# One run of scores for all four head groups instead of two runs for two each

### What does this kernel compute?

```python
x = x + pooling(x, W1, b1, v, type_ids)          # softmax of tanh(x W1 + b1) v under a mask, times x, / count
Q, K, V = x Wq.T + bq, x Wk.T + bk, x Wv.T + bv  # 16 heads of 8
x = x + (softmax(Q K.T / sqrt(8) + bias) V) Wo.T + bo   # dense or sparse by row
x = x + relu(x wi.T + low-rank) wo.T + low-rank         # expert by row, 512 hidden
h = gelu(x fc1.T + b)
x = x + concat(h fc2.T + b, h experts_w[indices].T + be)  # 96 shared outputs, 32 by expert
```

### What does the change do?

`scores` now issues the products of all four head groups in one run, cycling through the four row groups, into four banks (pS0, pS1, pA0, pA1). It stands where the first run stood, but ahead of group 2 of `final`; groups 2 and 3 of `final` now follow each other, and the second run between two hidden chunks is gone. The scorer's product for the next block goes to bank pB0 instead of pA1, with waits of its own. Block 0 keeps its two runs under the name `first_scores`. VectorE reads head group g from bank g.

```diff
-        pS = [pS0, pS1]
+        pS, SC = [pS0, pS1], [pS0, pS1, pA0, pA1]
...
-            def scorer_out(i):
+            def scorer_out(i, ps=pB0):
 
                 at(pe, th_sb, i + 1)
-                at(pe, q_sb, i)
-                mm(pA1[:, 0:P], vblk[:, :], th[:, :], start=True, stop=True).then_inc(s_ps, 1)
+                if ps is pB0:
+                    at(pe, low_sb, 2 * (i - 2) + 1)
+                    at(pe, x3n_sb, i - 2)
+                mm(ps[:, 0:P], vblk[:, :], th[:, :], start=True, stop=True).then_inc(s_ps, 1)
...
             def pooling(i):
...
                 at(pe, k_sb, i)
+                at(pe, sc_sb, G * i)
...
-            def scores(i, pair):
+            def scores(i):
+
+                at(pe, q_sb, i + 1)
+                at(pe, k_sb, i + 1)
+                at(pe, g_sb, FC * (i - 1))
+                at(pe, sc_sb, HG * i)
+                pe.sem_inc(sc_begun, 1)
+                last = [None] * HG
+                for g in range(G):
+                    for q in range(Q4):
+                        row = slice(P * g + S * q, P * g + S * q + S)
+                        for hg in range(HG):
+                            k = slice(S * hg, S * hg + S)
+                            last[hg] = mm(by_head(SC[hg])[S * q:S * q + S, :, g, :], qT[k, row], kb[k, :, row],
+                                          start=True, stop=True)
+                for hg in range(HG):
+                    last[hg].then_inc(sc_ps, 1)
+
+            def first_scores(i, pair):
...
                 if c == 2:
 
                     at(pe, x3n_sb, i - 1 if isinstance(i, int) and i == NBLK - 1 else i)
+                    if not (isinstance(i, int) and i >= NBLK - 2):
+                        at(pe, l0_step, L0_STEPS * (i + 2) + 1)
...
                 if next_block:
                     scorer_out(n + 1)
+                scores(n)
                 if last is not None:
                     final(last, 2)
-                scores(n, 0)
-                if last is not None:
                     final(last, 3)
                 values(n)
                 if last is None:
                     pe.wait_ge(w_low, 3)
                 hidden(n - 1, 0)
                 hidden_expert(n - 1, 0)
-                scores(n, 1)
                 hidden(n - 1, 1)
...
-            def score_max(i, g):
+            def score_max(i, g, banks=SC):
...
-                    pS[g % 2][:, :].rearrange("p (h t) -> p h t", h=H4), SCALE,
+                    banks[g][:, :].rearrange("p (h t) -> p h t", h=H4), SCALE,
```

More of the change, by code:

```diff
@@ L701, in scores @@
                     at(pe, k_sb, i + 1)
-                    at(pe, g_sb, FC * (i - 1))
                 at(pe, sc_sb, HG * i + 2 * pair)
@@ L914, in _ @@
             pe.wait_ge(vblk_sb, 1 + Q4)
-            scorer_out(0)
+            scorer_out(0, pA1)
             keep_busy(12, pS0, x2p[0])
@@ L926, in _ @@
             keep_busy(3, pS0, x2p[0])
-            scores(0, 0)
+            first_scores(0, 0)
             keep_busy(3, pA0, x2p[0])
@@ L931, in _ @@
             keep_busy(4, pA0, x2p[0])
-            scores(0, 1)
+            first_scores(0, 1)
             keep_busy(3, pA0, x2p[0])
@@ L941, in _ @@
             pe.wait_ge(aT_sb, 1)
-            scorer_out(1)
+            scorer_out(1, pA1)
             base_out(0, 2)
@@ L1108, in prepare_biases, with pool_weights @@
                 assert PREP_VEC[0] == P_FBIAS
-            def pool_weights(i, part):
+            def pool_weights(i, part, ps=pB0):
                 n = L0_STEPS * i
@@ L1115, in pool_weights @@
                     stt(l0s[:, :, :], masked[:, bass.ds(G * i, G), :], NEG,
-                        pA1[:, 0:P].rearrange("p (g l) -> p g l", g=G), ALU.mult, ALU.add).then_inc(l0_step, 1)
+                        ps[:, 0:P].rearrange("p (g l) -> p g l", g=G), ALU.mult, ALU.add).then_inc(l0_step, 1)
                     at(dve, l0_step, n + 1)
@@ L1240, in _ @@
             prepare_pooling()
-            pool_weights(0, 0)
+            pool_weights(0, 0, pA1)
             pool_weights(0, 1)
@@ L1248, in _ @@
             prepare_bias()
-            score_max(0, 0)
-            score_max(0, 1)
+            score_max(0, 0, 2 * pS)
+            score_max(0, 1, 2 * pS)
             prepare_product(W_O, pB1, 1)
@@ L1253, in _ @@
             turn(0, 0)
-            score_max(0, 2)
+            score_max(0, 2, 2 * pS)
             prepare_product(W_I, pB0, 3)
@@ L1258, in _ @@
             turn(0, 1)
-            score_max(0, 3)
-            pool_weights(1, 0)
+            score_max(0, 3, 2 * pS)
+            pool_weights(1, 0, pA1)
             turn(0, 2)
```

### What does the profiler show before the change?

One profiled execution on the slowest core, in us unless ns is written; L12 is line 12 of the kernel. 1 busy time (PEld: TensorE's weight loads), 2 busy tenths in 40 slices (PEclk: granted clock), 3 DMA queues, 4 the chain that ended last, 5 costly groups with the idle time before them and its releaser, 6 DMA issues.

```text
span 260.7 us, 12683 instructions
## 1 busy us (share of the span) xinstructions
PE 248.1 (95%) x4866; PEld 184.0 (71%) x4866; DVE 186.5 (72%) x349; ACT 137.7 (53%) x253; POOL 120.2 (46%) x242
## 2 busy tenths in 40 slices
PE   7899999888999999999999999999999999988994
PEld 5575556666687867787777768686878587857983
DVE  4879877874878877888878787878787878562031
ACT  3075563374628745673748382757196437542250
POOL 5867513454516452554445443536154436455330
PEclk9999999999999999999999999999999999999999
DMA  6979304640355216530554045603554541165011
GB/s 184 381 236 266 83 3 162 237 173 5 100 212 204 100 24 238 204 140 0 211 208 184 0 164 204 236 0 121 201 203 177 215 174 43 57 230 205 3 43 43
DMA packets 27326, 38.27 MB, mean 147 GB/s; under 512 B 10769, under 2 KB 11537, under 8 KB 27170
## 3 DMA queue, kind: packets, MB, share of 16 engines
q1 hardware_dynamic: 26578, 36.99, 39.7%
q10 hardware_dynamic: 720, 0.89, 1.3%
HBM read 10.60 MB, written 2.10 MB: 49 GB/s over the span
## 4 chain that ended last, share of the span: by engine, by line
PE 84%; DVE 8%; ACT 3%; issue 2%; DMA 2%; POOL 0%; ACTq 0%; DVEq 0%; POOLq 0%
PE pB L783 12%; PE pB L866 9%; PE pB L736 7%; PE pB L740 6%; PE pooled L711 6%; PE pB L737 6%; PE pooled L679 5%; PE pV L726 4%; PE pV L691 3%; PE pooled L673 3%; PE pV L732 2%; PE pooled L640 2%; PE pB L818 2%; DMA cols_s<-cols_dram 2%; PE pB L843 1%
## 5 line engine op out<-in xcount | busy, mean ns | idle before, releaser
L403 POOL COPY rw<-e3t_s 128x128 f32 x128 | 38.6, 302 | 55.1 <-issue 51.2
L382 POOL TENSOR_TENSOR sc<-sc,rmax 128x512 f32<-128x512 f32 x32 | 33.6, 1051 | 49.8 <-DVE rmax L1164 49.8
L783 PE MATMUL pB<-rwo,hid 128*32 128x128 f32 x1024 | 33.6, 275 | 1.2 <-issue 1.2
L507 ACT ACTIVATE ex<-sc 128x512 f32<-128x512 f32 x32 | 20.2, 630 | 27.2 <-POOL sc L382 26.7
L783 PEld LDWEIGHTS pB<-rwo,hid 128*32 128x32 f32 x1024 | 26.6, 109 | 5.1 <-issue 4.0
L1159 DVE SCALAR_TENSOR_TENSOR sc<-pooled,bias 128x512 f32<-128x512 f32 x32 | 21.7, 678 | 11.3 <-PE pooled L711 9.7
L413 POOL COPY rwo<-weff 128x512 f32 x32 | 21.9, 688 | 14.2 <-issue 5.6
L1170 DVE STREAM_TRANSPOSE pt<-ex 128x512 f32<-128x512 f32 x32 | 22.4, 701 | 7.2 <-ACT ex L507 7.1
L511 ACT ACTIVATE hid<-pB 128x512 f32<-128x512 f32 x32 | 18.3, 595 | 14.8 <-PE pB L740 14.6
L866 PE MATMUL pB<-rw,hT 128*32 128x128 f32 x768 | 24.4, 274 | 0.0
L1164 DVE TENSOR_REDUCE rmax<-sc 128x16 f32<-128x512 f32 x32 | 22.0, 686 | 1.1
(11 more groups left out here) (181 smaller groups left out, 521.7 us busy)
## 6 DMA issues: line engine op xcount, KB each, us to landing
rwo<-weff SPq DMA_DIRECT2D x96, 256.0 KB, 2.3
rw<-fc2t_dram SPq DMA_DIRECT2D x4, 768.0 KB, 12.3
xT<-xt_dram SPq DMA_DIRECT2D x7, 256.0 KB, 2.6
xN<-xn_dram SPq DMA_DIRECT2D x7, 256.0 KB, 2.9
out_dram<-o_s SPq DMA_DIRECT2D x7, 256.0 KB, 2.3
e3t_s<-e3t_dram SPq DMA_DIRECT2D x1, 1024.0 KB, 10.6
rwo<-ffn_w_dram SPq DMA_DIRECT2D x1, 896.0 KB, 6.3
rwo<-ffn_w_dram SPq DMA_DIRECT2D x1, 512.0 KB, 11.3
```

Of the source, the lines that this page charges most:

```text
L382: pool.tensor_tensor(sc[:, g % 2, :, :], sc[:, g % 2, :, :], rmax[:, g % 2, :].unsqueeze(2).to_broadcast([P, H, S]), ALU.subtract).then_in ...
L403: pool.tensor_copy(rw[:, r, :, SHARED:D], e3t_s[:, bass.ds(e, 1), :, :].rearrange("p o c n -> p (o c) n"))\
L783: last = mm(pB2[S * q:S * q + S, P * g:P * g + P], hid[:, c, tok], rwo[:, Q4 * g + q, c, :], start=(c == 0), stop=(c == FC - 1))
```

### How long did it take before?

| quantity | value |
| --- | --- |
| median of 3 executions | 261.66 us (261.25 to 266.24) |
| the profiled execution, its own time | 262.47 us |
| span of its trace | 260.7 us |
| TensorE products busy (PE) | 248.1 us, 95% |
| VectorE busy (DVE) | 186.5 us, 72% |
| ScalarE busy (ACT) | 137.7 us, 53% |
| GpSimd busy (POOL) | 120.2 us, 46% |
| TensorE's share of the chain that ended last | 84% |
| scores products, line 711, 1024 records | 18.4 us busy in union, 268 ns median each |

### Did it help?

Run time went up by 1.2%.

The changed kernel takes 264.98 us, the median of four executions (263.83 to 265.32), against 261.54 us for the kernel before: the ratio is 1.0124 with a 95% interval of 1.0100 to 1.0149. It is slower by 1.2%, or 3.4 us from median to median, where 6.7 us less were forecast. The profiled execution took 265.32 us, its trace spans 263.5 us.

A forecast was written before the change was run, and what follows sets the result against it. TensorE was taken to bound the kernel. Savings of 0.8, 0.27 and 0.2 us (1.27) less a 0.15 us wait left 1.1 us a step; six steps gave 261.7 - 6.7 = 255.0 us, range 251.5 to 259.5.

The forecast's parts named there:

- the steps that were to gain 1.1 us each: Middle and last steps: 1.27 us saved on TensorE less 0.15 us for a wait; six steps give 6.7 us.
- time taken off TensorE comes off the step: Middle step: TensorE's products follow almost without a gap, so its savings shorten the step unless a new wait takes them back.
- should keep their slack, as their chain also starts about a microsecond earlier: Weighing products in a step: claimed to gain no new wait, their chain starting about a microsecond earlier.
- the run was forecast at 1.35 us: Scores: one run of 128 records on four row groups replaces two of 1.08 us, saving 0.8 us a step.
- The paired last-layer groups: Last layer's groups placed in two pairs: 1.01 + 1.01 - 1.75 = 0.27 us saved a step.
- The restart of 0.2 us: Hidden product after a scores run takes 0.43 us instead of 0.23 us; this extra was to fall away.
- The wait for the keys: Start of the scores, just where VectorE finishes the masked keys: a wait charged at 0.15 us a step.
- Its gain was said to be lost: First step: TensorE waits 1.18 us within the expert products for something else, so that step's gain was expected to be lost.
- has its inputs in time: Scorer's product, moved to the other bank: claimed to have its inputs in time; no wait charged.
- the six that gain: Six of the seven steps, all but the first: 1.1 us each, 6.7 us together.
- The strongest way to a slower kernel: Row groups do not overlap, run takes 2.16 us, each step waits about 1 us more: about 265 us; no separate chance.

### Why was the prediction wrong?

The forecast was 255.0 us (251.5 to 259.5) and faster; measured were 264.98 us, slower. The main cause of the measured outcome: the steps that were to gain 1.1 us each gained nothing. The five loop steps (2 to 6) are 0.22 us longer together, because the products that weigh the values wait for ScalarE's copies of the values, as they already did in the kernel before; and the two steps outside the loop lost 1.47 and 1.71 us in the profiled execution. In the last step the loss is a stall of TensorE of 1.37 us, which ends a fixed time behind the loop and so swallows whatever the new order gains ahead of it, and a wait of 0.53 us for the keys.

- **What bounds a step.** It was said that time taken off TensorE comes off the step. The loop steps stayed at 27.50 to 27.61 us, against 27.48 to 27.57. The forecast held that the weighing products "should keep their slack, as their chain also starts about a microsecond earlier". There was no slack and no earlier start. That is the step that failed. The first maximum needs the whole run, since all four signals are given behind its last products; the run began earlier but took longer, and the maximum started 7.18 us after the start of the key and query products (133.06 against 125.88) where it had been 7.19 us (131.40 against 124.21). From it run the subtraction, the exponential, and only then the four value copies of 2.58 us. The weighing begins at their end, 13.00 us after the key and query products in the changed kernel (138.88) and 13.01 us before the change (137.22). In the kernel before, the products' row shows no wait there, but the weight loads of the weighing waited for the copies in all five loop steps (0.36 us, released by the copies, 1.8 us in total): this chain already ended last, and TensorE's own work just filled the time. Two runs bear it out. With half the columns left out of the run, so that it and the maximum end earlier, loop steps 3 to 6 became 0.26 to 0.41 us shorter. With the values' product and copies moved ahead in the changed kernel the wait went, and loop steps 3 to 6 took 27.27 to 27.33 us. That kernel took 261.36 us, but only 0.9 us of what it gained lie in the loop; most of the rest, 2.9 us, lies ahead of step 1's first output transpose, where its trace had the full clock.
- **The size of the gain.** Even without that wait the new order is worth 0.37 us a step, not 1.1: with the values' product and copies moved ahead in both kernels, steps 3 to 6 take 27.30 us on average against 27.67; step 2 gains nothing (27.68 against 27.67). Of the terms, the run was forecast at 1.35 us and takes 1.83: a gain of 0.33 instead of 0.8. The estimate took a rate of the weighing products, 10 ns a record, for products of 128 columns. Those have 36 columns, and the first two groups of them in the same step take 0.40 us for 32 records, 12.5 ns each; even with half the columns left out the run of scores takes 1.44 us. The paired last-layer groups gave 1.01 + 1.01 - 1.88 = 0.14 us instead of 0.27, as the 1.75 us came from a pair that did not stand behind a run of scores. The restart of 0.2 us fell away for the hidden product; the 0.13 us more for the pair may be part of it, which was not separated. The wait for the keys is 0.3 us instead of 0.15. Together 0.33 + 0.14 + 0.2 - 0.3 = 0.37 us, as measured.
- **The first step.** Its gain was said to be lost; nothing more. It lost 1.47 us in the profiled execution. That the scorer's product "has its inputs in time" is true of the loop but not here, where it waits 0.93 us until VectorE has read pB0; the wait for the values grew from 1.00 to 1.83 us; and in the profiled execution the clock fell to 1.2 GHz for about 3.5 us. An execution with the same step 1, like waits and the full clock reached step 1's first output transpose at 64.50 us, against 65.58, and 64.11 in the kernel before: about 0.4 us for the order, the rest with the clock. With the old order in this step alone the kernel took 263.81 us; the changed kernel's one execution at full clock took 263.83.
- **The last step.** It was counted with the six that gain. TensorE stood still for 1.37 us there, behind the 223rd product record counted from the step's first last-layer product, until 14.65 us after the first output transpose of step 6. The new order brings TensorE to that record sooner, as the 64 short records of the second run of scores now stand ahead of it; the kernel before gets there 15.3 us or more after its transpose and does not stall. Five filler products ahead of the scores shrank the stall to 0.60 us and moved it by five records; the kernel took 263.97 us, no more than without them. With the old order in this step alone it took 263.02 us and step 7 was 27.11 us long instead of 28.87. What the stall waits for is, as far as the traces show it, code: a packet of about 16 KB on a DMA queue of kind "instruction" comes 12.1 to 12.3 us after step 6's transpose in all seven traces that were read for it, and in the five with a stall it ends 2.2 to 2.5 us behind that packet. No row names the packet as the releaser, and whose code it holds is not shown. The Trainium skill, Runtime: NRT & Kernel Launch, section Instruction fetch mechanics, says that an engine's code is refilled in blocks of 16 KiB, 256 instructions, by a queue of its own, and that a taken branch outside the window stalls. The size of the packets, 0.33 MB in 20, agrees with such blocks; the stall here comes in straight code, 223 records behind the step's first last-layer product, and not at a branch.
- **The other side.** The strongest way to a slower kernel was named as 265 us, which is the measured time, but by luck, as the road was another: row groups that do not overlap at all and a wait of 1 us more in every step. The run is shorter than the two old ones (1.83 us against 2.16), and the losses lie in two steps.

### What carries over to other kernels?

An engine whose products follow one another without a gap can still be released by another engine. Take each semaphore it passes and compare the releaser's end with its own start, and read the waits of TensorE's weight loads as well as those of its products: here 0.05 us lay between the copies and the weighing in every loop step, and in the kernel before only the weight loads' row named the wait. Removing that wait was worth about 0.25 us a step, and with the wait in place the denser run gained nothing. When several results are signalled only at the end of one run, the first consumer starts later within that run, which can eat all of the gain. And steps outside a loop have to be costed by themselves: they have other waits, and behind a loop TensorE can stand still until a fixed time, so that faster products only wait longer. The packets of the instruction queue in the DMA view show where to look.

### What did the runs show of the hardware?

- Products of 32 rows and 32 columns on all four row groups do not run at twice the rate of two row groups: 128 records in 1.83 us against 64 in 1.08, 14.3 ns a record against 16.9. The Trainium skill, TensorEngine Tiling (Array Packing), section Tiling Modes, has 16 independent tiles for this shape; twice as many of them in use gave 1.18 times the rate here, 2.16 us against 1.83. With 64 columns in place of 128 the same 128 records take 1.44 us.
- TensorE stalled at a fixed record of the code behind a loop (the 223rd counted from the last layer's first product, 222nd in one trace) until 14.5 to 14.65 us after the last loop step's transposes, in all five traces that reached it sooner. A 16 KB packet of the instruction queue came 2.2 to 2.5 us before each of these ends. While the loop repeated (96 to 206 us in the changed kernel) no such packet was moved.
- Idle stretches of TensorE of 0.93 and 1.83 us, 8 us apart, were followed by 3.5 us at 1.2 GHz in one execution; stretches of 1.04 and 1.67 us at the same places in another were not. Why they differ is open.
